# Zeros and ones of the local attention copied by DMA, and three groups' schedules moved

## What was changed

ScalarE no longer fills vE and xnE and no longer writes vE's ones. SyncE copies vE from vD[:, 1] and xnE from qS[:, 1], 1 MB each, which hold the same zeros and ones, once the last expert stores have landed; the first writer of each of the four homes waits for the copies. The three first sums of the second group move behind the last expert tiles, in the second phase's VectorE program; its norms, projection, v and squares move a slot forward, and its dxt goes to the middle of slot 2. Some gathers and sums of the third group shift by a slot or more. The fourth group's chain moves three to six slots back, most of it five. The fifth group's gathers start at slot 17 and its first sums at 21 and 24.

```diff
@@ -95,26 +95,28 @@
         "qp": None, "nm_late": None, "kt0": -13, "qt0": -12, "kt1": -11, "kt2": -7, "qt2": -6, "qt1": -5, "kt3": -2, "qt3": -1}
 SELF_BY_SLOT = {
     1: {"load": None, **{f"gather{k}": None for k in range(2 * GS)},
-        "sum0": -1, "sum1": -1, "sum2": -1, "sum3": 0, "stat0": 0, "stat1": 0, "nm": None, "nm_late": 1, "xn0": 1, "xn1": 1,
-        "dxt": 2, "bias": 7, "qk0": None, "qk1": None, "qk2": None, "qk3": None, "qp": 3, "square": 3, "v": 4,
-        "reduce": 4, "guess": 4, "inv0": 4, "inv1": 5, "inv2": 5, "kn": 5, "qn": 5,
+        "sum0": None, "sum1": None, "sum2": None, "sum3": -1, "stat0": -1, "stat1": 0, "nm": None, "nm_late": 0, "xn0": 1, "xn1": 1,
+        "dxt": 2, "bias": 7, "qk0": None, "qk1": None, "qk2": None, "qk3": None, "qp": 2, "square": 2, "v": 3,
+        "reduce": 3, "guess": 3, "inv0": 4, "inv1": 4, "inv2": 5, "kn": 5, "qn": 5,
         "kt0": 6, "qt0": 7, "kt1": 7, "qt1": 8, "kt2": 9, "qt2": 10, "kt3": 11, "qt3": 12},
-    2: {"gather0": 1, "gather1": 1, "gather2": 2, "gather3": 2, "gather4": 3, "gather5": 3, "gather6": 4, "gather7": 4,
-        "sum0": 3, "sum1": 6, "sum2": 7, "sum3": 7, "stat0": 6, "stat1": 7, "nm": 8, "xn0": 8, "xn1": 9,
+    2: {"gather0": 1, "gather1": 1, "gather2": 1, "gather3": 1, "gather4": 2, "gather5": 2, "gather6": 6, "gather7": 6,
+        "sum0": 4, "sum1": 6, "sum2": 7, "sum3": 8, "stat0": 6, "stat1": 8, "nm": 9, "xn0": 9, "xn1": 9,
         "dxt": 10, "bias": 10, "qk0": 11, "qk1": 12, "qk2": 13, "qk3": 14, "square": 14, "v": 12, "reduce": 15,
         "guess": 16, "inv0": 16, "inv1": 17, "inv2": 17, "kn": 18, "qn": 18,
         "kt0": 19, "qt0": 20, "kt1": 21, "qt1": 22, "kt2": 23, "qt2": 24, "kt3": 25, "qt3": 26},
-    3: {"gather0": 5, "gather1": 5, "gather2": 7, "gather3": 8, "gather4": 9, "gather5": 10, "gather6": 11, "gather7": 12,
-        "sum0": 8, "sum1": 11, "sum2": 13, "sum3": 15, "stat0": 12, "stat1": 15, "nm": 16, "xn0": 16, "xn1": 16,
-        "dxt": 17, "bias": 17, "qk0": 18, "qk1": 19, "qk2": 20, "qk3": 21, "square": 21, "v": 25, "reduce": 22, "guess": 23,
-        "inv0": 23, "inv1": 24, "inv2": 25, "kn": 26, "qn": 27,
-        "kt0": 27, "qt0": 28, "kt1": 29, "kt2": 33, "qt2": 34, "qt1": 35, "kt3": 38, "qt3": 39},
-    4: {f"gather{k}": 10 + 2 * k for k in range(2 * GS)},
+    3: {**{f"gather{k}": 9 + k for k in range(2 * GS)},
+        "sum0": 12, "sum1": 14, "sum2": 19, "sum3": 20, "stat0": 14, "stat1": 20, "nm": 21, "xn0": 21, "xn1": 21,
+        "dxt": 22, "bias": 23, "qk0": 23, "qk1": 24, "qk2": 25, "qk3": 26, "square": 26, "v": 25, "reduce": 27, "guess": 28,
+        "inv0": 28, "inv1": 29, "inv2": 30, "kn": 31, "qn": 32,
+        "kt0": 33, "qt0": 34, "kt1": 35, "qt1": 36, "kt2": 37, "qt2": 38, "kt3": 39, "qt3": 40},
+    4: {**{f"gather{k}": 17 + k for k in range(2 * GS)}, "sum0": 21, "sum1": 24},
 }
 
 
 FRONT = {**{f"sum{b}": at for b, at in enumerate((40, 41, 42, 43))}, "stat0": 44, "stat1": 45, "nm": 47, "xn0": 48, "xn1": 49,
          "square": 54, "reduce": 56, "guess": 57, "inv0": 57, "inv1": 58, "inv2": 59, "kn": 60, "qn": 61}
+
+SECOND_SUMS = {0: TILES, 1: TILES + 1, 2: TILES + 2}
 
 FRONT_TURNED = {51: ("dx", 0), 52: ("qk", 0), 53: ("qk", 1), 54: ("v", 0),
                 **{62 + 2 * b: ("kt", b) for b in range(GS)}, **{63 + 2 * b: ("qt", b) for b in range(GS)}}
@@ -130,7 +132,8 @@
 
 BANK7_H = ("dxt", "qp", "v", "kt0", "qt0", "kt1", "qt1", "kt2", "qt2", "kt3", "qt3", "e0", "e1", "e2", "e3", "ft", "fmm")
 
-MIDDLE = (("qt0", 1), ("qt2", 1), ("kt3", 1), ("qt3", 1), ("kt3", 2), ("qt3", 2), ("e2", 7))
+MIDDLE = (("dxt", 1), ("qt0", 1), ("qt2", 1), ("kt3", 1), ("qt3", 1), ("qt1", 2), ("kt3", 2), ("qt3", 2), ("qt1", 3), ("kt2", 3),
+          ("qt3", 3), ("e2", 7))
 FIRST_H, LAST_H = -2, UNITS_H + 20
 
 
@@ -1610,17 +1613,23 @@
                 v, y, u = hn3[:, 0, :], hn3[:, 1, :], hn3[:, 2, :]
                 v3, y3 = [a.rearrange("p (b g) -> p b g", b=GS) for a in (v, y)]
 
+                def sums(g, b):
+                    at = GS * g + b
+                    dve.wait_ge(S["m_xb"], 16 * HOMES)
+                    dve.wait_ge(S[f"in_ya{b}"], 32 * (g + 1))
+                    for k, (rows_of, gate) in enumerate(((ya, gate_a), (yb, gate_b))):
+                        nc.vector.scalar_tensor_tensor(out=xb[:, g, b, :], in0=rows_of[:, b, :], scalar=gate[:, at:at + 1],
+                                                       in1=xb[:, g, b, :], op0=ALU.mult, op1=ALU.add)\
+                          .then_inc(S["d_cmb"], 1)
+                        dve.wait_ge(S["d_cmb"], 2 * at + k + 1)
+
                 def front(t):
                     x0 = xb[:, 0, :, :]
                     for b in range(GS):
                         if t == FRONT[f"sum{b}"]:
-                            dve.wait_ge(S["m_xb"], 16 * HOMES)
-                            dve.wait_ge(S[f"in_ya{b}"], 32)
-                            for k, (rows_of, gate) in enumerate(((ya, gate_a), (yb, gate_b))):
-                                nc.vector.scalar_tensor_tensor(out=x0[:, b, :], in0=rows_of[:, b, :], scalar=gate[:, b:b + 1],
-                                                               in1=x0[:, b, :], op0=ALU.mult, op1=ALU.add)\
-                                  .then_inc(S["d_cmb"], 1)
-                                dve.wait_ge(S["d_cmb"], 2 * b + k + 1)
+                            sums(0, b)
+                        if t == SECOND_SUMS.get(b):
+                            sums(1, b)
                     for k in range(2):
                         if t == FRONT[f"stat{k}"]:
                             ln_heads(dve, 0, [2 * k, 2 * k + 1], x0, "d_mv")
@@ -1763,7 +1772,19 @@
                 return u // 2
+
+            def copied(eng):
+                eng.wait_ge(S["in_g"], 16 * 6)
+
             def sync_program(sp):
+
+                sp.wait_ge(S["m_y"], TILES)
+                for k in range(STORES):
+                    sp.wait_ge(S[f"st_m{k}"], 16 * len(range(k, TILES, STORES)))
+                sp.wait_ge(S["m_pad"], 8)
+                for dst, src in ((vE, vD), (xnE, qS)):
+                    sp.dma_start(dst[:, :, :, :], src[:, 1]).then_inc(S["in_g"], 16)
                 for s in range(FIRST_H, LAST_H):
                     g = self_at(s, "load")
                     if g is not None and g >= HOMES:
@@ -1837,6 +1858,8 @@
                             pool.wait_ge(S[f"in_ctk{g % 2}"], 16 * (g // 2 + 1))
                             if g:
                                 pool.wait_ge(S["h_pv"], LOCAL_AT[g - 1] + 2 * b + 2)
+                            else:
+                                copied(pool)
                             nc.gpsimd.tensor_copy(vE[:, b, :, 0:DH],
                                                   ctk[:, g % 2, b, :].rearrange("p (h c) -> p h c", c=DH))\
                               .then_inc(S["e_vm"], 1)
@@ -1868,6 +1891,11 @@
 
 
                 def operands(s, middle):
+                    g = self_at(s, "dxt")
+                    if g is not None and (("dxt", g) in MIDDLE) == middle:
+                        bank7_free("dxt", g)
+                        pe.wait_ge(S["d_xn"], GS * g + GS)
+                        turn(bank7, xnD).then_inc(S["h7"], 1)
                     for b in range(GS):
                         g = self_at(s, f"kt{b}")
                         if g is not None and ((f"kt{b}", g) in MIDDLE) == middle:
@@ -2015,11 +2043,6 @@
                                                     src[:, b, 4 * a:4 * a + 4, :].rearrange("p j r -> p (j r)"), ident[:, :])
                         m.then_inc(S["h_t"], 1)
 
-                    g = self_at(s, "dxt")
-                    if g is not None:
-                        bank7_free("dxt", g)
-                        pe.wait_ge(S["d_xn"], GS * g + GS)
-                        turn(bank7, xnD).then_inc(S["h7"], 1)
                     g = self_at(s, "qp")
                     if g is not None:
                         bank7_free("qp", g)
@@ -2055,6 +2078,13 @@
             def scalar_program(act):
                 def got(name, g):
                     act.wait_ge(S["h7"], filled(name, g))
+
+
+                def turned_rows(s, middle):
+                    g = self_at(s, "dxt")
+                    if g is not None and (("dxt", g) in MIDDLE) == middle:
+                        got("dxt", g)
+                        nc.scalar.copy(xTd[:, :], bank7).then_inc(S["h7_read"], 1)
 
 
                 def operands(s, middle):
@@ -2094,13 +2124,9 @@
                 for k in range(2):
                     nc.scalar.copy(kTe[:, k, :, :].rearrange("p a n -> p (a n)"), mask4[:, 1:2].to_broadcast([128, 4 * N]))\
                       .then_inc(S["m_pad"], 1)
-                for home_of in (vE, xnE):
-                    nc.scalar.copy(home_of[:, :, :, :].rearrange("p b h c -> p (b h c)"),
-                                   zero[:, 0:1].to_broadcast([128, GS * H * 32])).then_inc(S["m_pad"], 1)
-                act.wait_ge(S["m_pad"], 11)
```

(13 more changed lines are left out.)

## What the kernel has to compute

```python
x = x + L0_attn(ln(x)); x = x + L0_xattn(ln(x), ctx); x = x + L0_ffn(ln(x))   # ffn: 8 experts, top 2
# L1_attn ("self" in the kernel, names with D)
h = ln(x)
q, k, v = heads(h @ Wq.T), heads(h @ Wk.T), heads(h @ Wv.T)
q, k = layernorm(q, gq, bq), layernorm(k, gk, bk)          # over the 8 features of a head
x = x + merge(softmax(causal(q @ k.T)) @ v) @ Wo.T + bo
# L1_xattn ("local" in the kernel, names with E): queries ln(x), keys and values ctx
s = where(|i - j| > 64, -inf, heads(ln(x)) @ heads(ctx).T / sqrt(8))
x = x + merge(softmax(s) @ heads(ctx)) @ W_proj.T + b_proj
x = x + quantised_linear(ln(x))                             # L1_ffn
```

## Where the time went without the edit

| what | value |
|---|---|
| time, median of 3 (lowest, highest) | 1620.05 us (1615.81, 1621.4) |
| profiled execution, its span | 1614.18 us, 1612.5 us |
| PE, DVE, ACT, POOL busy over the span | 88%, 75%, 70%, 35% |
| window 1062 to 1075 us: PE busy, granted clock | 8.55 of 13 us, 0.70 |
| window 1075 to 1100 us: PE busy, granted clock | 18.63 of 25 us, 0.91 |
| window 1135 to 1153 us: PE busy, DVE busy, clock | 13.70, 16.24 of 18 us, 0.91 |
| window 1160 to 1200 us: PE busy, granted clock | 38.44 of 40 us, 1.00 |
| three sums of the second group (DVE) | from 1062.64 us |
| first score reduction of the third phase (DVE) | 1064.59 us |

### Profiler output for the unedited kernel

How to read it: one execution, slowest core, us unless ns; L and a number is a source line. 1 busy time by engine, 2 the same in 40 slices (tenths; PEclk the granted TensorE clock), 3 DMA queues, 4 the chain that set the end, 5 groups by cost and what they waited for, 6 DMA issues and landing times.

```text
span 1612.5 us, 42833 instructions
## 1 busy us (share of the span) xinstructions
PE 1420.0 (88%) x15394; PEld 1058.0 (66%) x15394; DVE 1208.5 (75%) x2831; ACT 1126.5 (70%) x2838; POOL 569.7 (35%) x615
## 2 busy tenths in 40 slices
PE   2358999999999999999883999978899999999995
PEld 0125777777777767677672898856677677776663
DVE  3999889898988888775454565547778898887665
ACT  1127998888898888899771665656677767767653
POOL 0011424343534333303212211045556656545452
PEclk9999999999999999999995999989999999999997
DMA  6733141423222232100211322120000110000000
GB/s 175 162 95 82 47 92 47 106 53 74 73 70 51 54 96 50 66 21 5 70 62 51 93 66 58 55 60 18 9 26 10 36 37 11 22 22 3 22 9 14
DMA packets 78013, 87.56 MB, mean 54 GB/s; under 512 B 11121, under 2 KB 67313, under 8 KB 73329
## 3 DMA queue, kind: packets, MB, share of 16 engines
q1 hardware_dynamic: 70192, 72.58, 17.6%
q0 software_dynamic: 4096, 8.40, 1.7%
q10 hardware_dynamic: 3520, 3.84, 0.7%
HBM read 66.97 MB, written 17.83 MB: 53 GB/s over the span
## 4 chain that ended last, share of the span: by engine, by line
PE 76%; DVE 11%; issue 5%; ACT 3%; DMA 2%; ACTq 1%; another core or an unknown queue 1%; SPq 1%; DVEq 0%; POOL 0%
PE P L1896 9%; PE P L832 8%; PE P L699 7%; PE P L683 5%; PE P L1958 4%; PE P L1431 4%; PE P L814 4%; PE P L1912 3%; PE P L685 3%; PE P L802 3%; PE P L791 3%; PE P L786 3%; PE P L1863 3%; PE P L1982 2%; PE P L1399 2%
## 5 line engine op out<-in xcount | busy, mean ns | idle before, releaser
L884 ACT ACTIVATE pr<-P,nm 128x256 f32<-128x256 f32 x512 | 237.7, 490 | 3.3 <-DVE nm L1034 3.2
L2109 ACT ACTIVATE et<-P 128x1024 f32<-128x1024 f32 x128 | 131.2, 1025 | 104.0 <-PE P L1903 103.4
L1034 DVE TENSOR_REDUCE nm<-P 128x4 f32<-128x1024 f32 x128 | 156.4, 1222 | 61.4 <-PE P L685 52.9
L313 POOL TENSOR_TENSOR rstd<-ve,mhalf 128x4 f32<-128x4 f32 (+2 forms) x80 | 75.6, 947 | 269.9 <-DVE ve L308 269.7
L868 ACT COPY ptS<-P 128x512 f32<-128x512 f32 x256 | 136.8, 585 | 32.8 <-PE P L699 27.5
L699 PE MATMUL P<-ident,pr 128*128 128x128 f32 x1024 | 140.1, 280 | 10.4 <-issue 8.3
L859 ACT ACTIVATE pr<-pr,ri 128x256 f32<-128x256 f32 x256 | 118.5, 521 | 34.5 <-DVE pr L1025 33.8
L683 PE MATMUL P<-kt_w,qt_b 64*128 64x128 f32 x1024 | 126.7, 309 | 2.8 <-ACT pr L884 2.7
L699 PEld LDWEIGHTS P<-ident,pr 128*128 128x128 f32 x1024 | 110.1, 141 | 28.4 <-issue 15.0
L598 POOL TENSOR_TENSOR kv_w<-kv_w,r_w1h 128x512 f32<-128x512 f32 x48 | 61.1, 1274 | 164.2 <-DVE pr L1025 164.2
L604 POOL TENSOR_TENSOR kv_w<-kv_w,mixing 128x512 f32<-128x512 f32 x48 | 61.1, 1273 | 154.1 <-DVE pr L1025 154.1
(11 more groups left out here) (358 smaller groups left out, 4170.5 us busy)
## 6 DMA issues: line engine op xcount, KB each, us to landing
kv_w<-scr_v SPq DMA_DIRECT2D x16, 1024.0 KB, 8.1
r_w1h<-scr_r SPq DMA_DIRECT2D x16, 1024.0 KB, 10.8
xt<-scr_xs SPq DMA_DIRECT2D x71, 64.0 KB, 1.7
scr_ys<-yt SPq DMA_DIRECT2D x71, 64.0 KB, 1.5
x<-in_x SPq DMA_DIRECT2D x8, 256.0 KB, 9.9
scr_v<-mixing SPq DMA_DIRECT2D x8, 256.0 KB, 2.0
scr_r<-mixing SPq DMA_DIRECT2D x8, 256.0 KB, 2.0
xb<-in_x SPq DMA_DIRECT2D x8, 256.0 KB, 4.6
```

What stands on the lines that cost most here:

```text
L313: nc.gpsimd.tensor_tensor(rstd[:, k, lo:hi], ve[:, k, lo:hi], mhalf[:, lo:hi], ALU.pow).then_inc(S[rs_sem], 1)
L884: e = nc.scalar.activation(pr[:, s % 3, h * KEYS:(h + 1) * KEYS], scores(s)[:, h // 2, (h % 2) * KEYS:(h % 2 + 1) * KEYS], ACT.Exp, bias=n ...
L1034: nc.vector.tensor_reduce(nm[:, s % 3, 0:4].rearrange("p (a h) -> p a h", a=2), scores(s).rearrange("p a (h k) -> p a h k", k=KEYS), AX.X, ...
L2109: nc.scalar.activation(et[:, u % 4, :, :, :], scoresT, ACT.Exp).then_inc(S["h_exp"], 1)
```

## Measured

Run time stayed within half a per cent, down by 0.29%.

The changed kernel took 1614.01 us (median of 9, 1612.64 to 1618.07) against 1618.97 us for the kernel before in the same measurement (median of 9). The ratio is 0.9971, with a 95% interval of 0.9959 to 0.9982: about 5 us less, between 2.9 and 6.6 (1618.97 times 0.0018 and 0.0041).

The account below looks back on a forecast made before the run. ScalarE was taken to bound the border, VectorE slots five and six, TensorE (96% busy) the time after about 1160 us. 2.9 + 0.4 + 2 + 2 - 1 - 0.5 + 1, about 7 us, gave 1613 us, range 1605 to 1620.

Parts of the forecast that it names:

- ScalarE's fills at the border: Where expert tiles end and attention begins: without ScalarE filling vE, xnE and the ones, qm starts about 2.9 us sooner.
- The three sums moved behind the expert tiles: Ahead of the first score reduction: these three sums cost about 0.4 us, which the change saves.
- The second group's norms a slot sooner: Slots five and six, bound by VectorE: norms spread over three slots, 2 us back of 3.6 above the usual pace.
- the crowding of slot two: Slot two now takes the turned rows, projection and square together, so only 2 of 3.6 us were expected back.
- The fourth group's later chain: Near 1142 us, where ScalarE waits for VectorE: moving about five slots on saves perhaps 2 us, costs about 1 later.
- TensorE 96% busy after about 1160 us: After about 1160 us TensorE is busy for 96% of the time, and the change removes nothing there.
- A stall of 0.5 us for the copies: Slot three: v needs the copies at about 1078 us, they land at 1075 to 1080; likeliest stall 0.5 us.
- A clock that falls less: In the shorter gap at the border the clock falls less, which brings 1 us back.

## Afterwards

### Why the prediction was right in sum and wrong in its steps

The forecast was 1613 us, about 7 us less, with a range of 1605 to 1620. Measured were 1614.01 us, 5.0 us less than the kernel before. The direction and the time were right, but the terms were not, and errors of several microseconds cancelled: that the sum came within about 1 us of the measured time is luck. Slots are counted here by VectorE's score reductions, the first being slot 0. The gain that can be placed is in the third phase, which became 3.30 us shorter between its first and last score reduction (511.71 to 508.41 us, and 508.37 in a second trace).

The main cause is that two long slots became short. In the kernel before, the steps to slots 5 and 6 took 5.71 and 6.70 us, as gathers on GpSimd pushed its selection (the affine_select that masks the exponentials) onto VectorE's head norms: instructions of 0.23, 0.28 and 0.68 us took 1.79, 1.84 and 1.53. TensorE was busy for 3.53 us of the 6.70, and its granted clock was 0.66 and 0.69 in the two slots that followed. In the kernel before, VectorE's three instructions and the rows of these three slots (start and end, us, busy time of PE, PEld, DVE, ACT, POOL, granted clock, DMA):

```profile
1086.35 1.79 DVE L2246 TENSOR_SCALAR hn<-hn 128x128 f32<-128x128 f32 x1
1090.82 1.84 DVE L345 SCALAR_TENSOR_TENSOR hn<-hn 128x128 f32<-128x128 f32 x1
1094.32 1.53 DVE L2266 TENSOR_TENSOR kS<-qkv,hn 128x512 f32<-128x512 f32 x1
...
1089.68:1096.38 6.70, 3.53 (x58) 2.39 (x58) 6.50 (x9) 2.47 (x5) 3.60 (x4) 1.00 0.08 22
1096.38:1101.00 4.62, 3.52 (x38) 2.12 (x37) 2.98 (x10) 0.78 (x1) 0.00 (x0) 0.66 0.00 0
1101.00:1106.94 5.94, 5.85 (x67) 4.36 (x71) 4.83 (x11) 3.44 (x6) 2.94 (x3) 0.69 0.05 14
```

In the changed kernel these steps took 4.64 and 3.38 us, one instruction of the norms still being held up (1.17 us instead of 0.28). The clock stayed at 1.00, and from slot 3 to slot 9 it gained 7.13 us. Crowding ahead of slot 3 and in slots 22 to 42 takes part of it back.

Two parts of the change reach this gain separately, and they do not add up. With only the fourth and fifth groups' tables moved, the third phase was 3.10 us shorter. With everything but these tables it was 3.54 us shorter. Both together give 3.30. The other 1.7 us of the 5 lie within the variation of the first two phases, and no run assigns them.

- **ScalarE's fills at the border, forecast 2.9 us.** The first qm did come 2.9 us sooner, measured from the first reduction (4.45 us after it, not 7.35). But this is a gate's gain, not the path's. Behind the fills stood TensorE with its masks, scores and transposes. With the copies alone the first qm came 1.9 us sooner, the lead was 0.98 us at slot 3 and 0.1 us at the end. In the whole change, putting the fills back cost 1.5 us. The term was too large by half or more.
- **The three sums moved behind the expert tiles, forecast 0.4 us.** The first reduction follows VectorE's last expert output, as read in the traces, by 2.16 us before (1062.43 to 1064.59) and by 2.24 after (1065.39 to 1067.63). Nothing was gained, since VectorE's fourth sum and first statistics now stand there.
- **The second group's norms a slot sooner, forecast 2 us in slots five and six.** This term was too small, and one of its two reasons was missing. With the fourth and fifth groups' tables as before, so that the second and third groups' tables are left of the change to the slots, these slots bring 5.37 us from slot 3 to slot 9 (1.28 behind to 4.09 ahead); with the copies alone they bring nothing. No run separates the norms from the third group's gathers, which moved with them. The step that failed is the reading that the slots are long only because norms fill VectorE. VectorE was indeed busy there (6.50 of 6.70 us), but 2.40 us of the 6.70 were two instructions held up beside GpSimd's selection, and the two slots behind, at a lower clock of TensorE, were 2.8 us longer than in a kernel that differs only in the place of the fourth group's gathers. Moving only the fourth and fifth groups' tables, with the norms where they were, removed the 2.40 us and the lower clock and brought 5.5 us from slot 3 to slot 9. The forecast had the crowding of slot two right, without a price: the step to slot 3 is 6.36 us against 4.44, and the projection there took 2.98 us for eight matmuls where it had taken 1.89, at a granted clock of 0.66 instead of 1.00.
- **The fourth group's later chain, forecast +2 near 1142 us and -1 later.** Both sizes were wrong. The forecast also had TensorE 96% busy after about 1160 us, where slot 22 of the changed kernel begins, and took it that the change alters little there. From slot 15 to slot 22 the change gains 6.2 us (5.52 to 11.67 ahead), and from slot 22 to slot 42 it loses 9.0 again. In that first stretch the kernel before had TensorE busy for 3.02 us of a step of 6.07 (to slot 17) and then a granted clock of 0.67 in the next, of 5.22 us; in the change these steps were 4.78 and 3.88 us at 1.00. What pays for the loss is slots 4 to 9, which the forecast did not connect with this chain at all. With the tables of the fourth and fifth groups alone and the gathers put back early, the third phase is 514.28 us, 2.57 more than before. With the gathers late as well it is 508.61. So without the fourth group's late gathers the move costs, and these gathers earn 5.67 us: 2.40 from the two instructions held up, 2.8 in the two slots at the lower clock, and 0.5 later.
- **A stall of 0.5 us for the copies.** It did not occur. ScalarE's copy to vD at 1084.70 us starts without idle time. The DMA engines were 87% busy from 1068 to 1081 us, and the context loads landed after 7.6 us where they had taken 3.1, but no instruction is shown waiting for them.
- **A clock that falls less, forecast 1 us in the gap at the border.** There it did not come: over the 16 us from the first reduction TensorE was busy for 13.15 us instead of 11.36, and the granted clock was 0.68 in both traces. It came where the forecast did not look. From slot 3 to slot 9 the granted clock was 0.89 before and 1.00 after, from slot 14 to slot 22 0.95 and 1.00. In slots 26 to 34 it went the other way, 1.00 before and about 0.95 after.

The loss from slot 22 to slot 42 stands in the rows of these slots, first the kernel before, then the change:

```profile
1169.84:1249.71 79.87, 77.10 (x1222) 56.47 (x1225) 68.12 (x144) 58.16 (x110) 46.92 (x61) 1.00 0.06 18
...
1161.21:1250.04 88.83, 82.86 (x1234) 59.17 (x1238) 67.93 (x147) 60.81 (x118) 49.21 (x63) 0.98 0.06 17
```

VectorE's busy time stayed (68.12 and 67.93 us). TensorE, busy for 97% of this stretch before, got 5.8 us more of busy time, of which 2.8 are the fourth group's projection (P<-wD,xTd with 256 columns, 2.8 before and 5.6 us after), and its idle time rose from 2.8 to 6.0 us. So a chain moved into slots in which TensorE had 3% to spare. One slot in which VectorE was the bound is slot 28 of the changed kernel:

```profile
1188.47 1.22 DVE L2250 TENSOR_REDUCE qS<-P 128x8 f32<-128x1024 f32 x1
...
1190.09 1.05 DVE L341 TENSOR_SCALAR hn<-hn 128x128 int32<-128x128 int32 x1
...
1193.03 0.48 DVE L302 BATCH_NORM_STATS2 st<-xh 128x6 f32<-128x128 f32 x2
...
1193.97 1.23 DVE L2250 TENSOR_REDUCE qS<-P 128x8 f32<-128x1024 f32 x1
```

VectorE has no idle time between the two reductions, 5.50 us apart against 3.65 in the kernel before. The fourth group's inverse roots, now in slots 28 to 30, stand beside a local group's statistics and the fifth group's first ones. L341 took 1.05 us instead of 0.23, beside this selection of GpSimd, again behind a gather:

```profile
1189.95 1.10 POOL L1841 TENSOR_SCALAR_AFFINE_SELECT et<-et 128x1024 f32<-128x1024 f32 x1
```

The steps to slots 23, 29, 31, 37 and 38 hold most of the loss, and they are the same within 0.2 us in the kernel with these tables alone. The step to slot 23 was not VectorE's: it is idle for 1.98 us until TensorE's scores, and TensorE had waited 0.47 us for ScalarE's copy of a turned operand, which stood behind xnD (1.65 us). Which engine ends last in slots 37 and 38 is open.

The Trainium skill, "SBUF — State Buffer", section "Who interferes with whom", says that a VectorE instruction with two SBUF inputs contends with a GpSimd instruction that reads SBUF, while tensor_reduce on this chip never contends. The traces agree: the step of the inverse root and the product that makes kS, both with two SBUF inputs, took 1.83 and 1.54 us beside a selection, instead of 0.28 and 0.69, and the score reduction, which reads PSUM, kept its 1.23 us.

### What to carry to other kernels

Before a stage is called full of work on an engine, compare each instruction's length with the usual length of the same instruction: 0.28 us that became 1.83 is a collision, and here moving the other engine's work (the gathers) brought as much in these slots as moving VectorE's own. Then look one or two slots further: the slots behind the collision lost 2.8 us more to a lower granted clock. Test parts of a change by taking them out as well as by putting them in alone: two parts of 3.10 and 3.54 us gave 3.30 together. In a software pipeline, a chain that is moved out of a crowded slot is paid for where it lands, so give the whole ledger by slot and not only the slot that it leaves. A gate at a border is worth only its distance to the next one: ScalarE's two fills of 1.89 us each were worth 0.1 us alone and 1.5 in company.

### What was not expected of the hardware

- A pair of gathers issued by GpSimd, 0.94 to 1.06 us each, delayed the selection behind it, lengthened two VectorE instructions by 2.40 us in one slot, and left TensorE busy for 3.53 of its 6.71 us. In the next two slots the granted clock was 0.66 and 0.69, and with the gathers late it was 1.00. The gathers of one group, 4 to 5 slots earlier or later, were worth 5.67 us of the third phase.
- L348 began at 1090.61 us, ahead of the selection at 1091.18, and still ended behind it (1092.44 against 1092.28). So the earlier recorded start did not keep VectorE from being held up. A gather was running on GpSimd when L348 began (1090.23 to 1091.17 us). A gather by itself does not do this: in the kernel before, two sums of VectorE at 1080.74 and 1081.12 us kept their 0.34 and 0.35 us beside a gather that ran from 1080.38 to 1081.33.
- The third phase repeats within 0.04 us in two executions, and the executions' times still differ by several microseconds, since the third phase begins up to 5 us apart.
